# Quantized self-attention: the maximum as a scaled minimum, 32-row scores, and part of the evacuations on ScalarE

## What was changed

The row maximum by a reduction becomes a pass that multiplies the scores by the negative scale, in place in PSUM, and keeps the row minimum as it goes; ScalarE's scaling of the maximum goes away, and the exponentials read the scaled scores with scale -1. The scores contract over 32 rows, which hold two heads; GpSimd makes two masked copies (even and odd heads) of each half of a tile's queries, two instructions a tile instead of eight. Of every 8 heads, those numbered 2, 5 and 7 (6 of a tile's 16) have their transposed blocks evacuated on ScalarE, behind the exponentials of the third next head. There Relu of 1279 - x leaves 255 minus the clipped value; so for these heads a second matmul per block adds -255 times the values, and the rows of the output weights that belong to them change sign. A residual's statistics, formerly in one step, are spread over three heads.

```diff
+EVA = (2, 5, 7)
...
+        nsim_scale = sb("nsim_scale", [P, 2])
...
-        head_of16 = sb("head_of16", [P, HH], BF16)
+        parity16 = sb("parity16", [P, 2], BF16)
+        wo_sign = sb("wo_sign", [P, 1])
+        neg255 = sb("neg255", [P, P], BF16)
+        cst1279 = sb("cst1279", [P, 1])
...
-        QM = et_all[:, 0:S].bitcast(BF16).rearrange("p (h q) -> p h q", h=H)
+        QM = et_all[:, 0:2 * P].bitcast(BF16).rearrange("p (f e q) -> p f e q", f=DC, e=2)
...
+        def evacuations(h):
+
+            on_act = h % HH in EVA
+            own = [u for u in range(H) if (u % HH in EVA) == on_act]
+            return "sa_pta" if on_act else "sa_pt", own.index(h), len(own)
...
+            g.memset(neg255[:], -255.0).then_inc(signal("cst"), 1)
+            g.memset(cst1279[:], HROUND + 255.0).then_inc(signal("cst"), 1)
+
...
-            def sa_mask(t, pair):
-
-                h, half = 2 * pair, 2 * pair // HH
-                g.tensor_tensor(QM[:, h:h + 2, :], QT1[:, half, bass.ds(t * P, P)].unsqueeze(1).broadcast_to((P, 2, P)),
-                                head_of16[:, h % HH:h % HH + 2].unsqueeze(2).broadcast_to((P, 2, P)), ALU.mult).then_inc(signal("sa_qm"), 1)
+            def sa_mask(t, half):
+                q = QT1[:, half, t * P:(t + 1) * P] if isinstance(t, int) else QT1[:, half, bass.ds(t * P, P)]
+                g.tensor_tensor(QM[:, half], q.unsqueeze(1).broadcast_to((P, 2, P)),
+                                parity16[:].unsqueeze(2).broadcast_to((P, 2, P)), ALU.mult).then_inc(signal("sa_qm"), 1)
...
-            def sa_tile(t, last):
+            def sa_tile(t, first, last):
                 for h in range(H):
                     sa_round(t, h)
-
-                    if h % 2 and not last:
-                        sa_mask(t + 1, h // 2)
+                    if h == 1 and not first:
+                        sa_mask(t, 1)
+                    if h == HH + 1 and not last:
+                        sa_mask(t + 1, 0)
                     if h == 4:
                         sa_bias(t)
             pool.wait_ge(signal("a_q"), 6 * NCH)
-            for pair in range(H // 2):
-                sa_mask(0, pair)
-            sa_tile(0, False)
+            for half in range(DC):
+                sa_mask(0, half)
+            sa_tile(0, True, False)
             with pool.Fori(1, T - 1) as t:
-                sa_tile(t, False)
-            sa_tile(T - 1, True)
+                sa_tile(t, False, False)
+            sa_tile(T - 1, False, True)
...
             def sa_scores(b, t, h):
                 k = t * H + h
                 if not (isinstance(t, int) and k < 2):
                     pe.wait_ge(signal("sa_exp"), k - 1)
-                if h % 2 == 0:
-                    pe.wait_ge(signal("sa_qm"), H // 2 * t + h // 2 + 1)
+                if h % HH == 0:
+                    pe.wait_ge(signal("sa_qm"), DC * t + h // HH + 1)
+                half, i, e = h // HH, h % HH // 2, h % 2
                 for c in range(2):
-                    mm = pe.matmul(SP[:, 2 * (h % 2) + c, :], QM[:, h, :],
-                                   KT1[:, h // HH, b * S + c * 512:b * S + (c + 1) * 512], start=True, stop=True)
+                    mm = pe.matmul(SP[:, 2 * (h % 2) + c, :], QM[i * 32:(i + 1) * 32, half, e, :],
+                                   KT1[i * 32:(i + 1) * 32, half, b * S + c * 512:b * S + (c + 1) * 512], start=True, stop=True)
                 mm.then_inc(signal("sa_sp"), 1)
+
+            def sa_evacuated(t, h):
+                if h < 0:
+                    t, h = t - 1, h + H
+                if isinstance(t, int) and t < 0:
+                    return
+                name, before, of = evacuations(h)
+                pe.wait_ge(signal(name), t * of + before + 1)
             def sa_transposes(t, h):
                 k = t * H + h
                 pe.wait_ge(signal("sa_rn"), k + 1)
-                if not (isinstance(t, int) and k < 2):
-                    pe.wait_ge(signal("sa_pt"), k - 1)
+                sa_evacuated(t, h - 2)
                 for c in range(TB):
                     mm = pe.transpose(TP16[h % 2][:, c * P:(c + 1) * P], RN[:, h % SAB, c * P:(c + 1) * P], ident16[:])
                 mm.then_inc(signal("sa_tp"), 1)
             def sa_values(b, t, h):
-                pe.wait_ge(signal("sa_pt"), t * H + h + 1)
+                sa_evacuated(t, h)
                 if h == 0:
                     pe.wait_ge(signal("sa_on"), t)
+                on_act = h % HH in EVA
                 for c in range(TB):
-                    mm = pe.matmul(MP[:, 0, h * HD:(h + 1) * HD], PT[:, h % 2, c * P:(c + 1) * P],
-                                   V1[:, b * TB + c, h * HD:(h + 1) * HD], start=c == 0, stop=c == TB - 1)
+                    v = V1[:, b * TB + c, h * HD:(h + 1) * HD]
+                    mm = pe.matmul(MP[:, 0, h * HD:(h + 1) * HD], PT[:, h % 2, c * P:(c + 1) * P], v, start=c == 0,
+                                   stop=c == TB - 1 and not on_act)
+                    if on_act:
+                        mm = pe.matmul(MP[:, 0, h * HD:(h + 1) * HD], neg255[:], v, start=False, stop=c == TB - 1)
                 mm.then_inc(signal("sa_pv"), 1)
...
                 act.wait_ge(signal("sa_max"), k + 1)
-                s.activation(nms[:, i:i + 1], nmx[:, i:i + 1], ACT.Copy, scale=sim_scale[:, 0:1]).then_inc(signal("sa_nms"), 1)
-                act.wait_ge(signal("sa_nms"), k + 1)
                 if not (isinstance(t, int) and k < SAB):
                     act.wait_ge(signal("sa_rn"), k - SAB + 1)
-                s.activation(EX[:, h % SAB, :], SP[:, 2 * (h % 2):2 * (h % 2) + 2, :].rearrange("p a n -> p (a n)"), ACT.Exp,
-                             bias=nms[:, h % 2:h % 2 + 1], scale=sim_scale[:, 0:1],
+                s.activation(EX[:, h % SAB, :], SP[:, 2 * i:2 * i + 2, :].rearrange("p a n -> p (a n)"), ACT.Exp,
+                             bias=nms[:, i:i + 1], scale=-1.0,
                              accum_out=rsum[:, h % SAB:h % SAB + 1]).then_inc(signal("sa_exp"), 1)
+
+            def sa_evacuate(t, h):
+                if h < 0:
+                    t, h = t - 1, h + H
+                if isinstance(t, int) and t < 0 or h % HH not in EVA:
+                    return
+                k = t * H + h
+                act.wait_ge(signal("sa_tp"), k + 1)
+                if not (isinstance(t, int) and k < 2):
+                    act.wait_ge(signal("sa_pv"), k - 1)
+                s.activation(PT[:, h % 2, :], TP16[h % 2], ACT.Relu, scale=-1.0, bias=cst1279[:]).then_inc(signal("sa_pta"), 1)
...
             for h in range(H):
                 sa_exponentials(0, h)
+                sa_evacuate(0, h - 3)
             with act.Fori(1, T) as t:
                 for h in range(H):
                     if h == 4:
                     if h == 8:
                         sa_evacuate_output(t - 1)
                     sa_exponentials(t, h)
+                    sa_evacuate(t, h - 3)
+            for h in range(H - 3, H):
+                sa_evacuate(T - 1, h)
...
-            link(v.tensor_copy(head_of16[:], head_of[:]))
+            link(v.tensor_reduce(parity[:], head_of[:].rearrange("p (i e) -> p e i", e=2), AX, ALU.add))
+            link(v.tensor_copy(parity16[:], parity[:]))
+            link(v.tensor_tensor(wo_sign[:], head_of[:, EVA[0]:EVA[0] + 1], head_of[:, EVA[1]:EVA[1] + 1], ALU.add))
+            for h in EVA[2:]:
+                link(v.tensor_tensor(wo_sign[:], wo_sign[:], head_of[:, h:h + 1], ALU.add))
+            link(v.tensor_scalar(wo_sign[:], wo_sign[:], -2.0, 1.0, ALU.mult, ALU.add))
...
+                link(v.tensor_scalar(nsim_scale[:], tmp2[:], -SCALE, None, ALU.mult))
...
+            dve.wait_ge(s_in["w3"], 16 * len(WEIGHTS[13:]))
+            v.tensor_scalar(W["L3_xattn_a1_wo"][:], W["L3_xattn_a1_wo"][:], wo_sign[:], None, ALU.mult).then_inc(signal("wo_sign"), 1)
             dve.wait_ge(signal("a_q"), 6 * NCH)
             def sa_max(t, h):
                 dve.wait_ge(signal("sa_sp"), t * H + h + 1)
-                v.tensor_reduce(nmx[:, h % 2:h % 2 + 1], SP[:, 2 * (h % 2):2 * (h % 2) + 2, :].rearrange("p a n -> p (a n)"), AX,
-                                ALU.max, negate=True).then_inc(signal("sa_max"), 1)
+                s = SP[:, 2 * (h % 2):2 * (h % 2) + 2, :].rearrange("p a n -> p (a n)")
+                v.tensor_scalar(s, s, nsim_scale[:, 0:1], None, ALU.mult, ALU.min, accum_out=nms[:, h % 2:h % 2 + 1]).then_inc(signal("sa_max"), 1)
...
             def sa_evacuate(t, h):
                 k = t * H + h
+                if h % HH in EVA:
+                    return
                 dve.wait_ge(signal("sa_tp"), k + 1)
...
-            def sa_statistics(t, i):
-                statistics(t, i, 1)
+            def sa_statistics(t, step):
+                if step == 0:
+                    v.bn_stats(bst[:, 0, :], row(X, t)).then_inc(signal("sa_bst"), 1)
+                elif step == 1:
```

(27 more changed lines are left out.)

## What the kernel has to compute

```python
def _fq(x, delta, zp, n_bits):
    xi = _round_ste(x / delta) + zp
    xq = jnp.clip(xi, 0.0, 2.0 ** n_bits - 1.0)
    return (xq - zp) * delta

def _attn(x, ctx, wq, wk, wv, wo, bo, dq, dk, dv, dw):
    q = (x @ wq).reshape(b, n, H, DH).transpose(0, 2, 1, 3)
    k = (ctx @ wk).reshape(b, m, H, DH).transpose(0, 2, 1, 3)
    v = (ctx @ wv).reshape(b, m, H, DH).transpose(0, 2, 1, 3)
    sim = jnp.einsum('bhid,bhjd->bhij', _fq(q, dq, 128.0, 8), _fq(k, dk, 128.0, 8)) * SCALE
    attn = jax.nn.softmax(sim, axis=-1)
    out = jnp.einsum('bhij,bhjd->bhid', _fq(attn, dw, 0.0, 8), _fq(v, dv, 128.0, 8))
    return out.transpose(0, 2, 1, 3).reshape(b, n, D) @ wo + bo

h1 = _ln(x, ln1_g, ln1_b)
x = _attn(h1, h1, a1_wq, a1_wk, a1_wv, a1_wo, a1_bo, d_q1, d_k1, d_v1, d_w1) + x
```

## Baseline

| what | value |
|---|---|
| time, median of 3 runs (lowest to highest) | 1488.58 us (1485.81 to 1496.56) |
| span of the profiled execution | 1495.3 us |
| busy in the span: TensorE, VectorE, ScalarE, GpSimd | 83%, 69%, 55%, 41% |
| busy in the 100 us from 800 us on: TensorE, VectorE, ScalarE, GpSimd | 72.29, 96.21, 80.64, 82.58 us |
| TensorE's granted clock there | 0.95 of full speed |

### Profiler output for the unedited kernel

One profiled execution on the slowest core, in us unless ns is written; L12 is line 12 of the kernel. 1 busy time (PEld: TensorE's weight loads), 2 busy tenths in 40 slices (PEclk: granted clock), 3 DMA queues, 4 the chain that ended last, 5 costly groups with the idle time before them and its releaser, 6 DMA issues.

```text
span 1495.3 us, 28665 instructions
## 1 busy us (share of the span) xinstructions
PE 1238.7 (83%) x10071; PEld 828.5 (55%) x10071; DVE 1030.1 (69%) x1766; ACT 822.3 (55%) x1576; POOL 609.8 (41%) x772
## 2 busy tenths in 40 slices
PE   5999999999999998776767777777775676599998
PEld 3566676667766675444545545555453454446665
DVE  2465687777761225699999999999995999922211
ACT  2355566665652214687788887888882545421111
POOL 2122233333320000488888888888872333400000
PEclk7699999999999999899899999999995667779999
DMA  8200000110000001000000000000000000000000
GB/s 216 92 2 1 0 2 16 42 58 2 0 1 0 0 1 56 1 2 0 0 0 0 0 1 1 0 0 0 0 0 1 0 1 0 1 0 14 14 14 15
DMA packets 17940, 20.75 MB, mean 14 GB/s; under 512 B 2067, under 2 KB 16341, under 8 KB 17621
## 3 DMA queue, kind: packets, MB, share of 16 engines
q1 hardware_dynamic: 17877, 19.88, 4.4%
HBM read 15.68 MB, written 4.19 MB: 13 GB/s over the span
## 4 chain that ended last, share of the span: by engine, by line
PE 56%; DVE 18%; issue 13%; ACT 5%; POOL 3%; POOLq 3%; DVEq 1%; DMA 0%; ACTq 0%
PE SP L542 8%; DVE nmx L1389 8%; PE MP L656 8%; PE SP L807 8%; PE TP L561 7%; PE MP L572 4%; PE SP L677 4%; PE SP L726 4%; PE SP L525 4%; POOLq L409 2%; PE MP L587 2%; DVE ET L1401 2%; POOL E L410 2%; PE SP L705 2%; DVE mx L1143 1%
## 5 line engine op out<-in xcount | busy, mean ns | idle before, releaser
L1389 DVE TENSOR_REDUCE nmx<-SP 128x1 f32<-128x1024 f32 x256 | 311.5, 1217 | 15.1 <-PE SP L726 14.4
L1009 ACT ACTIVATE hT<-SP,nms,sim_scale 128x1024 f32<-128x1024 f32 x256 | 308.4, 1205 | 12.1
L410 POOL TENSOR_SCALAR E<-hT,rfac 128x1024 f16<-128x1024 f32 x256 | 287.3, 1122 | 43.5 <-issue 43.5
L726 PE MATMUL SP<-kq,ET 128*128 128x512 bf16 x512 | 168.1, 413 | 98.8 <-ACT hT L1009 94.8
L736 PEld LDWEIGHTS TP<-ident,E 128*128 128x128 f16 x2048 | 140.5, 104 | 97.7 <-POOL E L410 59.3
L736 PE MATMUL TP<-ident,E 128*128 128x128 f16 x2048 | 169.4, 230 | 16.1 <-POOL E L410 15.1
L1401 DVE TENSOR_SCALAR ET<-TP 128x1024 bf16<-128x1024 f16 x256 | 173.7, 679 | 2.0 <-PE TP L736 1.7
L955 ACT ACTIVATE ET<-TP 77x512 f32<-77x512 f32 x192 | 108.8, 591 | 115.3 <-PE TP L561 115.3
L369 POOL TENSOR_TENSOR E<-E,rec 128x1232 f32<-128x1232 f32 x32 | 72.0, 2252 | 189.6 <-DVE rec L1176 129.4
L369 POOL TENSOR_TENSOR hT<-hT,rec 128x1232 f32<-128x1232 f32 x32 | 72.3, 2259 | 175.9 <-DVE rec L1176 128.9
L542 PE MATMUL SP<-kq,QTr 128*128 128x308 f32 (+3 forms) x384 | 135.1, 462 | 3.3 <-DVE V L1086 2.5
(11 more groups left out here) (198 smaller groups left out, 2110.9 us busy)
## 6 DMA issues: line engine op xcount, KB each, us to landing
X<-in_x SPq DMA_DIRECT2D x4, 512.0 KB, 7.5
big<-in_L_xattn_W SPq DMA_DIRECT2D x2, 1024.0 KB, 11.8
scratch<-AT SPq DMA_DIRECT2D x4, 512.0 KB, 2.7
A<-scratch SPq DMA_DIRECT2D x2, 1024.0 KB, 5.3
big<-in_L_xattn_ff_w SPq DMA_DIRECT2D x1, 2048.0 KB, 7.4
out<-X SPq DMA_DIRECT2D x4, 512.0 KB, 2.9
w_L_xattn_ff_w<-in_L_xattn_ff_w SPq DMA_DIRECT2D x1, 1024.0 KB, 10.5
hT<-in_L_xattn_Wk SPq DMA_DIRECT2D x3, 256.0 KB, 6.9
```

Of the source, the lines that this page charges most:

```text
L410: g.tensor_scalar(RN[:, i, :], EX[:, i, :], rfac[:, i:i + 1], HROUND, ALU.mult, ALU.add).then_inc(signal("sa_rn"), 1)
L726: mm = pe.matmul(SP[:, 2 * (h % 2) + c, :], QM[:, h, :], KT1[:, h // HH, b * S + c * 512:b * S + (c + 1) * 512], start=True, stop=True)
L1009: s.activation(EX[:, h % SAB, :], SP[:, 2 * (h % 2):2 * (h % 2) + 2, :].rearrange("p a n -> p (a n)"), ACT.Exp, bias=nms[:, h % 2:h % 2 + ...
L1389: v.tensor_reduce(nmx[:, h % 2:h % 2 + 1], SP[:, 2 * (h % 2):2 * (h % 2) + 2, :].rearrange("p a n -> p (a n)"), AX, ALU.max, negate=True). ...
```

## On the chip

The edit cost 10.1% of the run time.

The changed kernel takes 1643.41 us (1642.93 to 1643.97) where the kernel before takes 1492.57 us in the same comparison: 1.1006 times, 95% interval 1.0961 to 1.1051. The span of the profiled execution is 1641.5 us. The forecast had the direction, but not the size, which lies above its range.

What follows compares the result with a forecast made beforehand. The prediction took TensorE's queue, held behind ScalarE's evacuations, to bound self-attention: three pairs (2.4 plus 2.6 us) and two heads at 2.05 make 19.1 us per 8 heads instead of 16. Adding 100 us, less 10 to 15, it gave 1570 us, range 1465 to 1620.

Steps and rivals of the forecast that it cites:

- The hold behind ScalarE's evacuations: Self-attention: TensorE's values wait for ScalarE's late evacuation, delaying the next scores; some 0.39 us a head, 100 us in all.
- The 32-row scores taken as costing the same as before: Self-attention score matmuls on TensorE: 0.65 us of scores a head in the sum, from 0.60 to 1.03 us before.
- A lower clock: TensorE's granted clock: if TensorE idles more, a lower clock would add to the time; no size given.
- The minimum's pass: VectorE in self-attention: reads as many f32 elements from PSUM as the maximum did; taken as 1.25 us a head.
- the 10 to 15 us that the forecast gave back for masks and statistics: Fewer masks ahead of the first tile and the spread statistics give back 10 to 15 us.
- The case against the forecast: Evacuations fit ScalarE's idle time without holding TensorE; VectorE sets 1.88 us a head, near 1458 us; faster by over 1%: 0.18.

## Afterwards

### Why the direction was right and the size was not

The change made the kernel slower by 151 us, from 1492.57 to 1643.41 us, and two parts of it account for that, each on its own worth about 90 us: the 32-row scores, which keep TensorE at its lower clock level, and ScalarE's evacuations, which stand in the wrong place of its queue. The forecast had the second and took the first for neutral; together with the lower clock, 1.03 us for a head's scores instead of 0.65, that is what put the result above its range.

- **The hold behind ScalarE's evacuations: right, and rightly sized.** The step was: ScalarE evacuates head h-3 behind exponentials h, TensorE has the values of h-3 in its queue ahead of scores h+2, so those scores wait for an evacuation that they don't need; summed, 2.39 us a head where 2.0 were, or some 100 us. With the 128-row scores put back and all else as changed, a head took 2.35 us and the kernel 1578.64 us, 1.058 times the kernel before, within 9 us of the 1570 us forecast (whose own terms give 1574 to 1579: 1488.58 plus 100, less 10 to 15). From 640 to 1200 us in that version 89 held pairs of heads took 4.87 us each where the forecast summed 5.0, and the other heads 2.05 us, as it had them. Within a pair some luck evened out: in one, ScalarE's evacuation took 1.10 us, as estimated, but the sixteen value matmuls held the scores for 0.44 us instead of 0.7, and the two score matmuls behind them took 1.01 us, at the lower clock, instead of 0.65. With the two calls on ScalarE exchanged in that version, evacuation first, a head took 1.90 us and the kernel 1475.61 us. So 103 us hang on the order of the two calls alone; ScalarE's added work, the second value matmuls and the minimum are in both versions. Part of it may be the clock, 0.84 with the hold and 0.97 without; that was not separated.
- **The 32-row scores taken as costing the same as before: the step that failed.** The sum had 0.65 us for a head's two score matmuls, near the 0.60 us of the full clock, and of the 32 rows it counted nothing but the masks that they save. In the changed kernel the granted clock of the stage is 0.52, near the 1.2 GHz level, where it was 0.94, and the two matmuls occupy 1.03 us, as do the eight transposes. The scores' shape alone does this: 32-row scores put into the kernel before, with nothing else changed but GpSimd's masks, which become fewer, brought its clock to 0.50 and its time to 1583.33 us, 1.059 times. In the changed kernel they cost 65 us (1643.41 less 1578.64). That is nearly all of the 73 us between forecast and result.
- **A lower clock, said the forecast, would come from an idler TensorE: not what lowered it here.** The clock was lowest where TensorE was busiest: 0.50 at 195 of 200 us busy with 32-row scores in the kernel before, and 0.84 at 137 us busy with 128-row scores and the hold. Part of that busy time is the lower clock itself (a score matmul's record is 603 ns in the changed kernel, 468 ns with 128 rows), but the edits tell cause from effect: with 32 rows the clock was 0.50 to 0.52 with the hold, without ScalarE's evacuations and with the evacuation moved ahead. Among the four kernels with 128-row scores the clock does follow the busy time: 0.84, 0.94, 0.97 and 0.97 at 137, 144, 151 and 157 of 200 us. The Trainium skill, TensorE: Matmul & The Clock Gate, section "What's actually happening", says that the clock is set by how busy the engine has recently been. With 128-row scores the traces agree; between 32 and 128 rows, by busy time as the profile counts it, they do not (0.50 at 195 us against 0.94 at 144). The measurement decides, and here the rows of the score matmuls mattered more than the time for which TensorE was busy.
- **Two causes do not add up.** Alone they cost 92 us (32 rows, against the kernel before) and 91 us (late evacuations, 1578.64 us against 1487.83 us of the same kernel without them); together 151 us. With 32 rows TensorE is nearly always busy (183 of 200 us with the hold, 195 to 200 without), so it has little idle time left to lose to the hold; that is argued from the busy times, not tested. The changed kernel without ScalarE's evacuations still took 1567.85 us, at a clock of 0.52. From 1643.41 us, the evacuation moved ahead with 32 rows kept won 57 us (1586.28), 128 rows with the evacuation left behind won 65 us (1578.64), and both together won 168 us (1475.61): each repair is worth more once the other is in.
- **The minimum's pass, put at 1.25 us: measured 1.29 us and a read of the accumulator of 0.14 us**, against 1.22 us for the maximum. It did not matter: with 128-row scores and no evacuations on ScalarE the kernel took 1487.83 us, 0.9964 times the kernel before. What makes up for the dearer pass, the 0.29 us of ScalarE's scaling that goes away or the spread statistics, was not tried, and so the 10 to 15 us that the forecast gave back for masks and statistics were not measured apart.
- **The case against the forecast was sound in its sum, but its condition was not met.** It said that VectorE's lighter load gives 1.88 us a head, and 1458 us, if the evacuations don't hold TensorE. With the evacuation ahead of the exponentials, and 128-row scores besides, a head took 1.90 us and the kernel 1475.61 us; with 32-row scores the order alone did not reach that (1586.28 us).

Why the clock stays low with 32-row scores is not shown by these runs: they varied the rows in the scores alone, from 128 to 32, and nothing between.

### What to carry to other kernels

When part of an engine's work moves to another, look for who waits for it in order: moved into ScalarE's idle time, the evacuations cost nothing only when each stood in the queue ahead of the exponentials instead of behind them, and that exchange of two calls was worth 103 us of 1579 (57 of 1643 at the lower clock). A matmul with fewer rows was not a cheaper matmul here, and it was a dearer one for all matmuls around it: read the granted clock of the stage after every change of a contraction's shape, and before adding up durations at the full clock. And when two changes hit one engine, undo them one at a time, since each can hide part of the other.

### What the hardware showed that was not expected

From 800 to 1000 us the clock stayed at or near its lower level (0.50 to 0.52) in all four kernels with 32-row score matmuls, with TensorE busy for 183 to 200 of 200 us; in the four with 128 rows it was 0.84 to 0.97, with TensorE busy for 137 to 157 us. At a given clock the rows make next to no difference to the duration of one. The score matmuls of two kernels, in the instruction list of the score tile (minimum, median and maximum in ns; the minimum is one at the full clock):

```profile
L724 PE MATMUL SP<-kq,ET x512: 371/602/629, 614.9 to 1267.4; 32*128 32x512 bf16 x171
```

```profile
L722 PE MATMUL SP<-kq,ET x512: 375/380/635, 609.9 to 1205.6; 128*128 128x512 bf16 x171
```

The first is the changed kernel, the second the same with 128 rows: 371 and 375 ns at best, 629 and 635 ns at worst, but medians of 602 and 380 ns. The Trainium skill, TensorE: Matmul & The Clock Gate, section "Why this matters for your kernels", says that a single matmul of 32 rows takes as long as one of 128. The trace agrees, at either level of the clock; the loss lies in which level is granted.
